# Attention loop of a four-layer graph network: eight pair buffers, rotating PSUM banks, evacuation and add on VectorE

## The chip, the cores and the metric

One core of a Trainium2 chip runs the whole program. The metric is the device time in microseconds; three runs of the kernel before are given, and one execution was also taken by the profiler. The engines are TensorE (PE, with PEld for its weight loads), VectorE (DVE), ScalarE (ACT), GpSimd (POOL) and SyncE (SP, which issues the DMAs).

## The reference

Four graph layers with residual connections work on x (2048 nodes by 256 features) and a sparse 0/1 matrix adj (2048 x 2048). The change touches the first layer alone, graph attention with 8 heads of 32 features:

```python
def _L0_gnn_ref(x, adj, W_w, W_b, a):
    h = (x @ W_w.T + W_b).reshape(Bn, H, D)
    a_src, a_dst = (a[:D, 0], a[D:, 0])
    s_src = jnp.einsum('bhd,d->bh', h, a_src)
    s_dst = jnp.einsum('bhd,d->bh', h, a_dst)
    e = jax.nn.leaky_relu(s_src[:, None, :] + s_dst[None, :, :], negative_slope=0.2)
    e = jnp.where(adj[:, :, None] == 0, jnp.float32(-1000000000.0), e)
    attn = jax.nn.softmax(e, axis=1)
    h_prime = jnp.einsum('ijh,jhd->ihd', attn, h).reshape(Bn, H * D)
    return jax.nn.elu(h_prime)
h = jnp.maximum(_layernorm(x, axis=-1), 0.0)
x = x + _L0_gnn_ref(h, adj, L0_gnn_W_w, L0_gnn_W_b, L0_gnn_a)
```

The other three (a mean over neighbours, five gated steps, a hard attention) follow in the same program and are not edited.

## The kernel before, in words

The program is a row of blocks with a barrier between them: loading, attention_layer, mean_layer, gated_layer, hard_attention_layer. In a block each engine has its own list of instructions, in the order in which it is written in the source; semaphores tie the lists together. Nothing is reordered by a scheduler.

The exponential of a leaky relu is split in two: for an edge (i, j) it is a product of an i-part and a j-part, with one pair of factors where the score s_i + d_j is positive and another where it is not. So a head needs the matrix "edge and positive" times features f (weighted by one factor), less the same matrix times features g, plus the matrix of all edges times g. attention_layer first makes hx (features and scores of all nodes), then runs head by head (n = 0 to 7):

- **mark** (L698 on DVE, L850 on ACT): for each tile j of 128 nodes, 16 in a head, a 128x2048 fp8 matrix of 0 and 1 that says where the score is positive. Two tiles make a pair; a pair p lies in one of four buffers, p modulo 4. ACT marks pairs 0, 2, 3, 5, 7 and DVE pairs 1, 4, 6.
- **keep_edges** (L707, DVE): the pair is masked in place with the adjacency, as 1024 32-bit words.
- **make_f** (L677, L679), **high** (L830 to L832, ACT) and **parts** (L687 to L689): the features f and g of the next head in fp32, their fp16 rounding, and the fp16 remainders, so that a product of fp16 keeps more digits.
- TensorE (L601, L606): for each of 16 tiles j and each of 16 output tiles t one matmul of the pair buffer (132 columns) and one of the adjacency (66 columns), 512 in a head. Results lie in PSUM banks 0 to 5, three output tiles to a bank; every output has two halves (from the high and from the low fp16 parts). The loop is a hardware loop (Fori) of four turns with two heads each, so TensorE branches back three times.
- **evacuate** (L840, ACT): after a head, six copies from PSUM to `sums`, of 396 numbers per partition five times and of 132 once. TensorE may start the next head in a bank when that bank is copied.
- **merge** (L715, L717, L720, DVE; for the last head L796 to L801 on POOL): adds the halves, multiplies by the i-part, adds the two terms into `total`.

Behind the loop, in four groups of four tiles, come **divide** (L756 to L766, DVE), an exponential (L869, L871, ACT), **elu** (L772, DVE), and the addition to x (L808, POOL). The next layer's block begins when all engines are through.

The semaphores of the steps below are edge_made and edge_free (a pair is masked; a pair is used up), fg_used (a head is finished on TensorE), evacuated, merged, hi_made and lo_made.

## Time and profile before

| | |
|---|---|
| three runs, us | 2146.57, 2147.04, 2143.92 (median 2146.57) |
| the profiled execution, its own time | 2144.01 us |
| its span | 2142.2 us |
| mean granted TensorE clock | 0.949 |
| busy: PE, PEld, DVE, ACT, POOL | 1821.1, 1000.6, 1032.5, 875.4, 367.3 us |
| the loop of eight heads, with masks (L707) and marks (L850) | 64 masks of 1220 ns, 80 marks on ACT of 1992 ns |

Busy times are shares of one engine's own time; a matmul's end is modelled, so a busy PE is not a PE at its peak. Start times count from the first instruction. In a row of the timeline, the last bracket gives how long the engine stood idle before the instruction and what released it. Two instructions on one engine overlap a little in these rows: the time from start to start is shorter than the duration.

### The profile page before, as it was taken

To read this page: it belongs to the slowest core of one execution; us is meant where nothing else is said; L and a number is where in the kernel's file an instruction comes from. 1 tells how busy PE (TensorE), PEld (TensorE's weight loads), DVE (VectorE), ACT (ScalarE), POOL (GpSimd) and SP (SyncE) were. 2 spreads that over 40 slices of the span, in tenths; PEclk is the share of its full clock that TensorE was granted. 3 is DMA by queue.
4 is the path that set the end of the run, shared out by engine and by line. 5 is a ranking of instruction groups with operands and counts; after the bars stand their busy time and mean duration, and the time that the engine had idled before them with its cause. 6 is when DMAs were issued, how large, how long until landed. Compare 5 with 4: busy or idle time off the path is not lost. (4 is left out here: it accounts for less than half of the span.)

```text
span 2142.2 us, 35329 instructions
## 1 busy us (share of the span) xinstructions
PE 1821.1 (85%) x14464; PEld 1000.6 (47%) x14464; DVE 1032.5 (48%) x1759; ACT 875.4 (41%) x951; POOL 367.3 (17%) x97
## 2 busy tenths in 40 slices
PE   5268787389899999999999999999999586777776
PEld 4248787345444444444444444444444343444444
DVE  5777777743512221223122212221222769999997
ACT  5648778320211121113111311131112357888887
POOL 1000000300000000000000000000000007999997
PEclk9579999789999999999999999999999788999999
DMA  7511010020000000000000000000000040000000
GB/s 299 186 50 41 23 42 22 1 88 1 3 1 1 1 1 2 1 1 1 2 1 1 1 2 0 1 1 1 1 1 1 15 112 10 6 7 5 5 7 7
DMA packets 17268, 50.81 MB, mean 24 GB/s; under 512 B 3688, under 2 KB 11496, under 8 KB 13800
## 3 DMA queue, kind: packets, MB, share of 16 engines
q1 hardware_dynamic: 17136, 48.85, 6.8%
q8 instruction: 108, 1.77, 0.3%
q14 instruction: 24, 0.20, 0.0%
HBM read 36.91 MB, written 5.64 MB: 20 GB/s over the span
## 5 line engine op out<-in xcount | busy, mean ns | idle before, releaser
L907 PE MATMUL psum<-arena 128*128 128x512 fp8e4 x2816 | 615.2, 380 | 9.6 <-DVE arena L1390 7.5
L1283 PE MATMUL psum<-arena 128*128 128x512 f16 x2160 | 487.0, 380 | 0.0
L907 PEld LDWEIGHTS psum<-arena 128*128 128x128 f16 x2816 | 275.3, 98 | 342.2 <-issue 14.5
L1800 DVE CUSTOM_DVE_ANT_0 arena<-psum,arena 128x1024 f32<-128x1024 f32 x256 | 313.4, 1252 | 28.8 <-issue 22.8
L1283 PEld LDWEIGHTS psum<-arena 128*128 128x128 f16 x2160 | 201.6, 98 | 253.7 <-issue 27.2
L1390 DVE SCALAR_TENSOR_TENSOR arena<-psum,arena 128x512 f16<-128x512 f32 x80 | 55.3, 692 | 458.6 <-ACT arena L1480 458.6
L1847 POOL TENSOR_SCALAR arena<-arena 128x2048 uint8<-128x2048 f32 x48 | 260.6, 5436 | 89.7 <-DVE arena L1800 89.6
L1489 ACT ACTIVATE arena<-psum,arena,scales 128x512 f32<-128x512 f32 x120 | 93.3, 777 | 368.7 <-PE psum L1283 368.7
L1690 PE MATMUL psum<-arena 128*128 128x512 f16 x512 | 154.7, 390 | 93.4 <-DVE arena L1800 90.0
L601 PE MATMUL psum<-arena 128*128 128x132 f16 x2048 | 195.9, 223 | 43.3 <-DVE arena L707 24.6
L403 POOL PARTITION_ALL_REDUCE scales<-scales x5 | 1.8, 364 | 1341.1 <-DVE scales L385 1341.1
L601 PEld LDWEIGHTS psum<-arena 128*128 128x128 fp8e4 x2048 | 189.2, 100 | 47.4 <-issue 45.6
L1480 ACT ACTIVATE arena<-psum 128x512 f16<-128x512 f32 x80 | 47.8, 597 | 386.4 <-PE psum L907 386.4
L606 PE MATMUL psum<-arena 128*128 128x66 f16 x2048 | 195.0, 197 | 2.9 <-issue 2.8
L606 PEld LDWEIGHTS psum<-arena 128*128 128x128 fp8e4 x2048 | 187.1, 98 | 4.0 <-issue 4.0
L1903 ACT ACTIVATE arena<-arena 128x2048 uint8<-128x2048 f32 x80 | 160.3, 2003 | 7.0 <-DVE arena L1800 7.0
L1415 DVE SCALAR_TENSOR_TENSOR arena<-arena 128x512 f32<-128x512 f32 x40 | 27.5, 688 | 273.0 <-ACT arena L1489 273.0
L850 ACT ACTIVATE arena<-arena 128x2048 fp8e4<-128x2048 f32 x80 | 153.2, 1992 | 2.8 <-PE psum L601 2.8
L1894 ACT ACTIVATE arena<-psum 128x1024 uint16<-128x1024 uint16 x128 | 129.6, 1024 | 58.2 <-PE psum L1716 58.2
L1690 PEld LDWEIGHTS psum<-arena 128*128 (+1 forms) x512 | 30.6, 98 | 161.3 <-DVE arena L1800 144.4
L1704 PE MATMUL psum<-arena 128*128 128x64 f16 x2048 | 81.6, 194 | 14.9 <-ACT arena L1894 14.9
L707 DVE TENSOR_TENSOR arena<-arena 128x1024 uint32<-128x1024 uint32 x64 | 76.1, 1220 | 35.9 <-ACT arena L850 35.9
(198 smaller groups left out, 1720.9 us busy)
## 6 DMA issues: line engine op xcount, KB each, us to landing
arena<-in_adj_dram SPq DMA_DIRECT2D x16, 1024.0 KB, 5.9
arena<-s_rows_dram SPq DMA_DIRECT2D x8, 1024.0 KB, 5.0
arena<-arena SPq DMA_DIRECT2D x48, 128.0 KB, 2.3
parts_dram<-arena SPq DMA_DIRECT2D x1, 3392.0 KB, 11.5
arena<-parts_dram SPq DMA_DIRECT2D x1, 3392.0 KB, 13.4
arena<-in_L_WgT_dram SPq DMA_DIRECT2D x1, 2304.0 KB, 14.7
arena<-in_x_dram SPq DMA_DIRECT2D x1, 2048.0 KB, 10.4
out_dram<-arena SPq DMA_DIRECT2D x16, 128.0 KB, 1.7
```

The costliest lines, as they stand in the source:

```text
L601: mm = nc.tensor.matmul(o, buffer[:, t * P:(t + 1) * P], fg[:, u, j, 0:2, :, :].rearrange("p a b v -> p (a b v)"), start=(j == 0 and t % 3 ...
L606: last = nc.tensor.matmul(o[:, 2 * V:4 * V], a_cols[:, j, t * P:(t + 1) * P], fg[:, u, j, 2, :, :].rearrange("p b v -> p (b v)"), start=Fa ...
L850: nc.scalar.activation(pairs[p % RING][:, j % 2, :], s_rep[:, n % 2, :], ACT.Sigmoid, scale=STEEP, bias=small["steep_d"][:, j, n:n + 1], s ...
L907: mm = nc.tensor.matmul(c.psum[:, bank, :], values[:, j, k * P:(k + 1) * P], moving[b // FT][:, j, chunk * CH:(chunk + 1) * CH], start=(j ...
L1283: mm = nc.tensor.matmul(bank, mp[b][:, k, g * P:(g + 1) * P], mov, start=False, stop=(last and n == total))
L1489: nc.scalar.activation(out[:, g % FT, :], c.psum[:, GB + g % 3, :], ACT.Tanh, bias=bias[:, g:g + 1], scale=scale).then_inc(gate_read, 1)
L1690: mm = nc.tensor.matmul(c.psum[:, 2 * half + q, :], qs[:, k % H, bass.ds((2 * i + k // H) * P, P)], ks[:, k % H, col:col + CH], start=True ...
L1704: mm = nc.tensor.matmul(c.psum[:, 6 + u, 2 * HD * h:2 * HD * (h + 1)], marks_t[:, k % 2, t // 2, :, t % 2], values[:, t, h, :, :].rearrang ...
L1800: nc.vector.tensor_tensor_reduce(scores[:, k % 4, at], c.psum[:, 2 * half:2 * half + 2, :].rearrange("p b n -> p (b n)"), mask[:, (k // H) ...
L1847: nc.gpsimd.tensor_scalar(hard[:, n % 4, :], scores[:, n % 4, :], best[:, n % 4, 1:2], None, ALU.is_equal).then_inc(marked_pool, 1)
L1894: nc.scalar.activation(marks_t16[:, n % 2, :], c.psum[:, 4 + n % 2, :].bitcast(U16), ACT.Copy, scale=float(-ONE8 if own else ONE8), bias=f ...
L1903: nc.scalar.activation(hard[:, m % 4, :], scores[:, m % 4, :], ACT.Sign, bias=best[:, m % 4, 1:2], scale=-1.0).then_inc(marked_act, 1)
```

## The change

- The pair buffers become eight, one for each pair of a head, and a mark waits for the use of the same pair one head earlier. `sums`, whose place they take in part, is gone.
- The PSUM banks rotate: head n uses banks (6n + b) modulo 8, so the next head begins in the two banks that the last one didn't use. For fixed addresses TensorE's loop body holds four heads in place of two.
- DVE evacuates: a tensor_reduce over the two halves reads a bank and writes the sum to `both`. ACT has no evacuation any more.
- ACT marks 11 of 16 tiles and DVE 5 (before 10 and 6).
- make_f moves behind the second mask, and its four instructions become two; high becomes one activation of 1056 elements, parts a subtraction and a negated copy.
- The tail has no POOL: the last merge and the addition to x are DVE's. ACT makes relu(-v) and exp of its negative, so that DVE's min falls away.

```diff
-    PAIR_AT = (W0, W0 + 4 * KB, F + 34 * KB, F + 38 * KB)
+    PAIR_AT = (W0, W0 + 4 * KB, F + 34 * KB, F + 38 * KB, F + 42 * KB, F + 46 * KB, W0 + 20 * KB, W0 + 24 * KB)
-    ACT_PAIRS, DVE_PAIRS = (0, 2, 3, 5, 7), (1, 4, 6)
+    PSUM_BANKS = 8
+    def bank_of(n, b):
+        return (BANKS * n + b) % PSUM_BANKS
+    DVE_TILES = (2, 3, 8, 9, 13)
+    ACT_TILES = tuple(j for j in range(NT) if j not in DVE_TILES)
...
-            with pe.Fori(0, H // 2) as i:
-                for u in range(2):
-                    n = 2 * i + u
+            with pe.Fori(0, H // 4) as i:
+                for v in range(4):
+                    n, u = 4 * i + v, v % 2
...
-                            o = c.psum[:, t // 3, 4 * V * (t % 3):4 * V * (t % 3 + 1)]
+                            o = c.psum[:, bank_of(v, t // 3), 4 * V * (t % 3):4 * V * (t % 3 + 1)]
...
+            link(nc.vector.tensor_scalar(e_scaled, e_both, h_scale, None, ALU.mult))
             def make_f(n):
...
-                for g, e in enumerate(("ed", "eg")):
-                    col = small[e][:, :, n:n + 1]
-                    nc.vector.scalar_tensor_tensor(fbuf[:, u, :, g, 0:HD], hx[:, :, n * HD:(n + 1) * HD], h_scale,
-                                                   col.broadcast_to([P, NT, HD]), ALU.mult, ALU.mult).then_inc(f_made, 1)
-                    nc.vector.tensor_scalar(fbuf[:, u, :, g, HD:V], col, WEIGHT_SCALE, None, ALU.mult).then_inc(f_made, 1)
+                nc.vector.tensor_tensor(f_n[:, :, :, 0:HD], h_n, e_scaled[:, :, :, n:n + 1].broadcast_to([P, 2, NT, HD]),
+                                        ALU.mult).then_inc(f_made, 1)
+                nc.vector.tensor_scalar(f_n[:, :, :, HD:V], col, WEIGHT_SCALE, None, ALU.mult).then_inc(f_made, 1)
             def parts(n):
...
-                nc.vector.tensor_tensor(fg[:, u, :, 0, 1, :], f, fg[:, u, :, 0, 0, :], ALU.subtract)
-                nc.vector.tensor_tensor(fg[:, u, :, 1, 1, :], fg[:, u, :, 2, 0, :], g, ALU.subtract)
-                nc.vector.tensor_tensor(fg[:, u, :, 2, 1, :], g, fg[:, u, :, 2, 0, :], ALU.subtract).then_inc(lo_made, 1)
+                nc.vector.tensor_tensor(low, fbuf[:, u], high, ALU.subtract).then_inc(g_lo_made, 1)
+                dve.wait_ge(g_lo_made, n + 1)
+                nc.vector.tensor_scalar(fg[:, u, :, 1, :, :], fg[:, u, :, 2, :, :], -1.0, None, ALU.mult
+                                        ).then_inc(lo_made, 1)
             def mark(n, p):
-                if n * PAIRS + p >= RING:
-                    dve.wait_ge(edge_free, n * PAIRS + p - RING + 1)
+                if n:
+                    dve.wait_ge(edge_free, PAIRS * (n - 1) + p + 1)
...
+            def evacuate(n):
+                dve.wait_ge(fg_used, n + 1)
+                if n:
+                    dve.wait_ge(merged, 2 * n)
+                for b in range(BANKS):
+                    k = min(3, NT - 3 * b)
+                    parts_of = c.psum[:, bank_of(n, b), 0:4 * V * k].rearrange("p (t a v) -> p t v a", a=2, v=V)
+                    nc.vector.tensor_reduce(both[:, 3 * b:3 * b + k].rearrange("p t g v -> p (t g) v"), parts_of, AX_X, ALU.add
+                                            ).then_inc(evacuated, 1)
             def merge(n):
-                nc.vector.tensor_tensor(both, sums[:, :, :, 0, :], sums[:, :, :, 1, :], ALU.add).then_inc(merged, 1)
...
+            evacuate(H - 1)
+            merge(H - 1)
...
-                nc.vector.scalar_tensor_tensor(v_all[:, ts], v_all[:, ts], 0.0, e_all[:, ts], ALU.max, ALU.add
+                nc.vector.scalar_tensor_tensor(v_all[:, ts], e_all[:, ts], -1.0, v_all[:, ts], ALU.add, ALU.max
                                                ).then_inc(elu_made, 1)
+                xg = x[:, ts].rearrange("p t f -> p (t f)")
+                dve.wait_ge(elu_made, g + 1)
+                nc.vector.tensor_tensor(xg, v_all[:, ts].rearrange("p t h v -> p (t h v)"), xg, ALU.add)
...
             def high(n, u):
...
-                nc.scalar.activation(fg[:, u, :, 0, 0, :], f, ACT.Copy)
-                nc.scalar.activation(fg[:, u, :, 1, 0, :], g, ACT.Copy, scale=-1.0)
-                nc.scalar.activation(fg[:, u, :, 2, 0, :], g, ACT.Copy).then_inc(hi_made, 1)
+                if n >= 2:
+                    act.wait_ge(fg_used, n - 1)
+                nc.scalar.activation(fg[:, u, :, 0:3:2, 0, :], fbuf[:, u], ACT.Copy).then_inc(hi_made, 1)
...
             for n in range(H):
                 mark(n, 0)
                 mark(n, 2)
-                if n:
-                    evacuate(n - 1)
                 mark(n, 3)
+                mark(n, 5)
                 if n + 1 < H:
                     high(n + 1, (n + 1) % 2)
-                mark(n, 5)
+                mark(n, 6)
                 mark(n, 7)
-            evacuate(H - 1)
             for g in range(NT // 4):
...
-                nc.scalar.activation(e, e, ACT.Exp).then_inc(exps, 1)
+                nc.scalar.activation(e, v, ACT.Relu, scale=-1.0).then_inc(exps, 1)
                 act.wait_ge(exps, 4 + 2 * g + 1)
-                nc.scalar.activation(e, e, ACT.Copy, bias=-1.0).then_inc(exps, 1)
+                nc.scalar.activation(e, e, ACT.Exp, scale=-1.0).then_inc(exps, 1)
```

The order on VectorE in a head in mid-loop, before: marks are L698, masks L707, the merge of the head before L715 to L720, make_f L677 and L679, parts L687 to L689.

```order
L698 TENSOR_SCALAR arena<-arena 128x2048 x2
L707 TENSOR_TENSOR arena<-arena 128x1024 x3
L715 TENSOR_TENSOR arena<-arena 128x1056
L717 TENSOR_TENSOR arena<-arena 128x1056
L720 TENSOR_TENSOR arena<-arena 128x16x33
L698 TENSOR_SCALAR arena<-arena 128x2048 x2
L707 TENSOR_TENSOR arena<-arena 128x1024 x2
L677 SCALAR_TENSOR_TENSOR arena<-arena 128x16x32
L679 TENSOR_SCALAR arena<-arena 128x16
```

And now: marks L710, masks L719, make_f L687 and L689, the evacuation of the head before L729, its merge L735 and L738.

```order
L710 TENSOR_SCALAR arena<-arena 128x2048 x2
L719 TENSOR_TENSOR arena<-arena 128x1024 x2
L687 TENSOR_TENSOR arena<-arena 128x2x16x32
L689 TENSOR_SCALAR arena<-arena 128x2x16
L719 TENSOR_TENSOR arena<-arena 128x1024
L729 TENSOR_REDUCE arena<-psum 128x198 x5
L729 TENSOR_REDUCE arena<-psum 128x66
L710 TENSOR_SCALAR arena<-arena 128x2048 x2
L719 TENSOR_TENSOR arena<-arena 128x1024 x2
L735 TENSOR_TENSOR arena<-arena 128x1056
L738 TENSOR_TENSOR arena<-arena 128x16x33
```

make_f stands before the third mask, and the six reduces stand where the merge stood, ahead of the marks of tiles 8 and 9.

The order on ScalarE in mid-loop, before: marks L850, evacuation L840, high L830 to L832.

```order
L850 ACTIVATE arena<-arena 128x2048 x8
L840 ACTIVATE arena<-psum 128x396 x5
L840 ACTIVATE arena<-psum 128x132
L850 ACTIVATE arena<-arena 128x2048 x2
L830 ACTIVATE arena<-arena 128x16x33
L831 ACTIVATE arena<-arena 128x16x33
L832 ACTIVATE arena<-arena 128x16x33
```

And now, from the first head on (L835 is high, L845 are marks, with the table load of the first):

```order
L835 ACTIVATE arena<-arena 128x16x2x33
L845 ACT_TABLE_LOAD
L845 ACTIVATE arena<-arena 128x2048 x8
L835 ACTIVATE arena<-arena 128x16x2x33
L845 ACTIVATE arena<-arena 128x2048 x11
```

Nothing that reads PSUM is left between ScalarE's marks, and high stands after eight of the eleven.

## Rows read from the trace of the kernel before

**Rows 1.** Stretches: length, busy us of PE, PEld, DVE, ACT, POOL; TensorE's clock.
```profile
158.10:393.50 235.40, 196.87 (x4096) 191.99 (x4096) 174.40 (x181) 173.22 (x142) 0.00 (x0) 0.95 0.09 30
200.00:205.00 5.00, 1.89 (x43) 1.76 (x41) 1.93 (x3) 5.00 (x4) 0.00 (x0) 1.00 0.00 0
215.00:220.00 5.00, 1.81 (x21) 1.73 (x21) 3.88 (x4) 5.00 (x7) 0.00 (x0) 0.61 0.01 3
```

**Rows 2.** Timeline of TensorE: start us, us, engine line op, [idle before <-releaser].
```profile
158.12 0.27 PE L601 MATMUL psum<-arena 128*128 128x132 f16 x1 [7.85 <-DVE arena L707]
...
186.41 0.22 PE L601 MATMUL psum<-arena 128*128 128x132 f16 x1 [1.62 <-ACT arena L840]
...
218.19 0.27 PE L601 MATMUL psum<-arena 128*128 128x132 f16 x1 [4.03 <-issue]
...
236.91 0.22 PE L601 MATMUL psum<-arena 128*128 128x132 f16 x1 [1.82 <-DVE arena L707]
...
265.49 0.22 PE L601 MATMUL psum<-arena 128*128 128x132 f16 x1 [3.18 <-DVE arena L707]
...
279.14 0.27 PE L601 MATMUL psum<-arena 128*128 128x132 f16 x1 [4.14 <-issue]
...
369.87 0.22 PE L601 MATMUL psum<-arena 128*128 128x132 f16 x1 [1.62 <-ACT arena L840]
...
393.16 0.20 PE L606 MATMUL psum<-arena 128*128 128x66 f16 x1
```

**Rows 3.** Waits from 158 to 396: us in total, times, longest us.
```profile
DVE arena L707 <- ACT arena L850: 35.1, 16, 3.2
```

**Rows 4.** Timeline of VectorE and ScalarE in the third head.
```profile
235.54 1.23 DVE L707 TENSOR_TENSOR arena<-arena 128x1024 uint32<-128x1024 uint32 x1 [3.22 <-ACT arena L850]
...
238.54 2.35 DVE L707 TENSOR_TENSOR arena<-arena 128x1024 uint32<-128x1024 uint32 x2
240.81 2.48 DVE L698 TENSOR_SCALAR arena<-arena 128x2048 fp8e4<-128x2048 f32 x2
...
231.63 15.24 ACT L850 ACTIVATE arena<-arena 128x2048 fp8e4<-128x2048 f32 x8
```

**Rows 5.** Instructions by line and form: busy us, mean ns of one, idle before.
```profile
L717 DVE TENSOR_TENSOR arena<-arena 128x1056 f32<-128x1056 f32 x7 | 8.8, 1258 | 0.2
L720 DVE TENSOR_TENSOR arena<-arena 128x528 f32<-128x528 f32 x7 | 5.0, 709 | 0.2
L646 DVE TENSOR_REDUCE arena<-arena 128x1 f32<-128x1024 f32 x4 | 4.9, 1220 | 0.1
L871 ACT ACTIVATE arena<-arena 128x1024 f32<-128x1024 f32 x4 | 4.2, 1057 | 0.1
L652 DVE TENSOR_REDUCE arena<-arena 128x8 f32<-128x128 f32 x1 | 0.4, 372 | 0.0
L651 DVE TENSOR_REDUCE arena<-arena 128x1 f32<-128x4 f32 x1 | 0.2, 157 | 0.0
```

**Rows 6.** Timeline of ScalarE ahead of the loop.
```profile
149.51 0.67 ACT L830 ACTIVATE arena<-arena 128x528 f16<-128x528 f32 x1 [1.92 <-DVE arena L679]
...
151.28 1.28 ACT L850 ACT_TABLE_LOAD   x1
```

**Rows 7.** Timeline of the tail: VectorE, POOL, and TensorE's first instruction of the next layer.
```profile
402.46 2.23 DVE L756 SCALAR_TENSOR_TENSOR arena<-arena 128x264 f32<-128x264 f32 x4
...
406.65 0.69 DVE L766 TENSOR_SCALAR arena<-arena 128x1024 f32<-128x1024 f32 x1
407.26 1.22 DVE L772 SCALAR_TENSOR_TENSOR arena<-arena 128x1024 f32<-128x1024 f32 x1
408.39 3.78 DVE L756 SCALAR_TENSOR_TENSOR arena<-arena 128x264 f32<-128x264 f32 x4
...
427.04 2.34 POOL L808 TENSOR_TENSOR arena<-arena 128x1024 f32<-128x1024 f32 x1 [1.17 <-DVE arena L772]
...
431.39 0.58 PE L888 MATMUL psum<-arena,pattern 128*34 128x512 fp8e4 x1 [38.04 <-PEq L66]
```

More of the change, by code:

```diff
@@ L461, in attention_layer @@
     small = {}
+    e_both, e_scaled = (c.view(at, [2, NT, H], F32) for at in (q, AT_SP + 30 * KB))
     for n in ("ed", "eg", "es", "et", "neg_d", "u", "tmp", "rden", "steep_d"):
@@ L501, in attention_layer, with tiles_until @@
     BANKS = -(-NT // 3)
-    RING = len(pairs)
     PAIRS = NT // 2
-    ACT_PAIRS, DVE_PAIRS = (0, 2, 3, 5, 7), (1, 4, 6)
+    PSUM_BANKS = 8
[3 more added lines that the diff above has]
+    ACT_TILES = tuple(j for j in range(NT) if j not in DVE_TILES)
     STEEP = 2.0 ** 64
+    def tiles_until(tiles, n, p):
+        return len(tiles) * n + sum(j <= 2 * p + 1 for j in tiles)
     with nc.Block() as block:
@@ L590, in _ @@
                     for j in range(NT):
-                        buffer = pairs[j // 2 % RING][:, j % 2, :]
+                        buffer = pairs[j // 2][:, j % 2, :]
                         if j % 2 == 0:
@@ new lines, in keep_edges @@
+                if not (2 * p in DVE_TILES and 2 * p + 1 in DVE_TILES):
+                    dve.wait_ge(marked_act, tiles_until(ACT_TILES, n, p))
+                nc.vector.tensor_tensor(pairs32[p], pairs32[p], a_cols32[:, p, :], ALU.bitwise_and).then_inc(edge_made, 1)
+            def evacuate(n):
[7 more added lines that the diff above has]
+                                            ).then_inc(evacuated, 1)
@@ L728, in _ @@
                 keep_edges(n, 1)
+                if n + 1 < H:
+                    make_f(n + 1)
                 keep_edges(n, 2)
                 if n:
-                    merge(n - 1)
+                    evacuate(n - 1)
+                else:
+                    dve.wait_ge(mean_summed, 1)
+                    nc.vector.tensor_scalar(mean_h[:, :, 0:HD], c.psum[:, 6, 0:D].rearrange("p (h v) -> p h v", v=HD),
+                                            h_mean, None, ALU.mult).then_inc(evacuated, PSUM_BANKS - BANKS)
+                    nc.vector.memset(mean_h[:, :, HD:V], WEIGHT_SCALE).then_inc(prep, 1)
                 mark(n, 4)
@@ L734, in _ @@
                 keep_edges(n, 4)
-                if n + 1 < H:
-                    make_f(n + 1)
+                if n:
+                    merge(n - 1)
                 mark(n, 6)
@@ L757, in divide @@
                                                    flat, ALU.mult, ALU.add).then_inc(tail, 1)
-                dve.wait_ge(tail, done + 4)
+                dve.wait_ge(tail, 1 + 5 * g + 4)
                 rden = small["rden"][:, ts, :]
@@ L789, in _ @@
             nc.gpsimd.tensor_copy(et2[:, :, :, 1], small["et"]).then_inc(et_spread, 1)
-            def merge(n, first=0, tiles=NT, done=0):
-                at, count = slice(first, first + tiles), 3 * (n + done)
-                if count:
-                    pool.wait_ge(merged, count)
-                pool.wait_ge(evacuated, BANKS * (n + 1) + -(-(first + tiles) // 3))
-                nc.gpsimd.tensor_tensor(both[:, at], sums[:, at, :, 0, :], sums[:, at, :, 1, :], ALU.add).then_inc(merged, 1)
-                pool.wait_ge(merged, count + 1)
-                nc.gpsimd.tensor_tensor(both[:, at], both[:, at], et2[:, at, n, :].unsqueeze(3)
-                                        .broadcast_to([P, tiles, 2, V]), ALU.mult).then_inc(merged, 1)
-                pool.wait_ge(merged, count + 2)
-                nc.gpsimd.tensor_tensor(total[:, at, n, :], both[:, at, 0, :], both[:, at, 1, :], ALU.add).then_inc(merged, 1)
-            for g in range(NT // 4):
-                merge(H - 1, 4 * g, 4, g)
-            for g in range(NT // 4):
-                pool.wait_ge(elu_made, g + 1)
-                xg = x[:, 4 * g:4 * g + 4].rearrange("p t f -> p (t f)")
-                nc.gpsimd.tensor_tensor(xg, v_all[:, 4 * g:4 * g + 4].rearrange("p t h v -> p (t h v)"), xg, ALU.add)
         @block.scalar
```

77 lines of the change are left out of this document (29 added, 48 removed).

## The prediction

> **What bounds the kernel now.** I read three views, in this order. First the table by stretches, to size the part that the change touches: the eight heads take 235.4 us [rows 1], and the tail behind them, up to the next layer, 38.0 (below); nothing else of the 2142.2 us span is edited. In the same rows TensorE's granted clock is what a wait costs beyond itself: 1.00 in the slice 200 to 205, which holds a wait of 3.1 us, and 0.61 in 215 to 220.
>
> Second TensorE's own order of time [rows 2]. The last head begins at 369.87 and its last matmuls at 393.16, with nothing between: with their 0.20 us its end is 393.36, so a head without a wait takes 23.49 us, and eight take 187.9. The loop takes 393.36 - 158.12 = 235.24 us. One turn of the loop (two heads, 218.19 to 279.14) is 60.95 us and shows the 13.97 us above 2 x 23.49 = 46.98: 1.82 and 3.18 before pair 5 of either head (the instruction behind 320 matmuls), 1.62 between its two heads (as at 186.41), and the rest, 7.35 us, belongs to the loop's back edge: 4.14 us of "issue", a few tenths before and after it, and the matmuls at the lower clock level that follow. The first head shows a slow start too: 186.41 less the wait of 1.62 less 158.12 less a wait of 1.82 at its pair 5, as in the third head, is 24.85, 1.4 above 23.49. The terms give 187.9 + 1.4 + 3 back edges of 7.35 + 4 x 1.82 + 3 x 3.18 + 4 x 1.62 = 234.7, which leaves 0.5 of the loop unexplained.
>
> Third the waits [rows 3]. TensorE waits at pair 5 for VectorE's mask, but VectorE was waiting itself: sixteen times, 35.1 us in all, for ScalarE's marks. ScalarE is not short of time either. Its 8 marks take 15.24 us [rows 4], and it idles until features are made. The bound is the order with four buffers: no engine is full, and each is held by another in turn.
>
> **The buffers and the order of the loop.** With eight pair buffers a mark waits only for the same pair of the head before, a whole head earlier, and features are made behind pair 1. So I take the pair-5 waits as gone (4 x 1.82 + 3 x 3.18 = 16.8 us), if both helpers fit within a head. ScalarE then has 11 marks at (15.24 - 0.10) / 8 = 1.89 and one activation of 1056 elements at about 1.08 (1.057 for 1024 [rows 5]): 21.9 us. VectorE has 5 marks at (2.48 - 0.08) / 2 = 1.20 and 8 masks at 2.27 / 2 = 1.14 (238.54 to 240.81, whose two masks show 2.35: 0.08 overlap) [rows 4], 15.1 together; make_f a 1024-element tensor_tensor and a small one, 1.2; parts one of 1056, 1.29, and the negated copy, priced between 0.4 and 1.26; merge 1.26 + 0.71 [rows 5]; and the new evacuation, 4.2 below. That is 24.1 to 24.9, within 25.5, the head forecast below; so the negated copy costs nothing unless VectorE is the bound. What is queued behind the evacuation on VectorE is marks 8 and 9 and mask 3, ready 4.2 + 2.4 + 1.1 = 7.7 us after a head ends; TensorE wants pair 3 only after 3/8 of a head, 8.8 us, plus its own wait. The spread rows on SP's queue are asked for when the marks of two heads before are done, now earlier.
>
> **The loop's turns.** Four heads to a turn leave one back edge of three: 2 x 7.35 = 14.7 us less. The longer body has no cost that I can see here, since a head in straight code shows none [rows 2].
>
> **The evacuation.** Before, a head ends and ScalarE comes when its marks are done; TensorE waits 1.62 for the first bank only. Now VectorE stands ready at the head's end and reads six banks; TensorE has two free ones and needs bank k+2 when reduce k is done. With d for a full bank's reduce and starts d - 0.09 apart (each pair in rows 4 overlaps by about that), the fourth reduce is done 0.14 + d + 3(d - 0.09) after the head, 0.14 more until TensorE sees it, and TensorE has then spent 5 x 0.276 = 1.38 us on five banks (three tiles at 92 ns per pair of matmuls). The wait is 4d - 1.37 us. (0.14 is what lies in rows 2 and 4 between the mask's end, 235.54 + 1.23, and TensorE at 236.91.)
>
> No row shows this reduce: 396 numbers out of PSUM, each read 132 bytes from the one before it, 198 results. Below, a reduce that reads in a line: 1220 ns for 1024 and 157 for 4 make 1.04 ns per element [rows 5], so d = 0.57. Nearest is the one reduce that jumps at every element (L652): 372 ns for 128, (372 - 157) / 124 = 1.73 ns per element, so **d = 0.84**; I take it. Above: L652's surplus of 0.086 us may belong to its 8 results instead, 10.7 ns each; then d = 0.57 + 198 x 0.0107 = 2.7.
>
> The Trainium skill, "Vector Engine (DVE) Microarchitecture Reference", section 5.2 Measured stream behaviour on trn2, says that a source that jumps at every element runs at 1.73 ns per column, and small steps at up to 2.50; the row agrees with the former. Its figures are for SBUF; "Advanced Engine Details and Errata", section PSUM Cachelines, asks for pairs of adjacent elements in PSUM too. By 2.50 ns d would be an estimated 1.14, and the result about 9 us later than mine.
>
> With d = 0.84 a boundary costs 1.98 us. Seven boundaries, of which the one on the back edge is hidden by its 4 us: 6 x 1.98 = 11.9. The loop: 187.9 + 1.4 + 7.35 + 11.9 = 208.6, against 235.2: **-26.7 us**.
>
> **The start.** ScalarE rounded in three activations, 149.51 to the table load at 151.28 [rows 6]; now one of 1.08, while e_scaled and the merged make_f take what the four instructions took. **-0.7 us**.
>
> **The tail.** It was 431.39 - 393.36 = 38.0 us. Now: the semaphore 0.14; five reduces 0.75 apart and one of 132 elements, 0.38, 4.1; merge 1.97 and 0.06 between; four divides without POOL beside them, 4.19 each (402.46 to 406.65; with POOL at work the first four take 3.78 in place of 2.23 [rows 7]), 16.8; four elu steps of 1.25 and an addition to x at 1.14 each, 9.6; and the 2.0 from the last write (427.04 + 2.34) to the next layer. 34.7 in all, **-3.3 us**. ScalarE's relu and exp, 1.06 each, fit behind the 2.4 us of elu(g-1); the table load that is now on the path of the first group fits behind the second divide.
>
> Sum: -26.7 - 0.7 - 3.3 = -30.7, against the profiled execution's 2144.0: 2113.3. The runs shown lie up to 3 us above that execution, their median 2.6; I add half and say **2115**. As a function of d the sum is -55.3 + 29.3 d.
>
> **The rivals.**
> (a) PSUM is read at full rate, d = 0.57: -38.6, 2105 on the profiled time, 2107 here. For it: nothing in the trace jumps in PSUM, so the surplus of L652 may be SBUF's alone. Chance 0.22.
> (b) Jumps cost twice L652's surplus, since the step is shorter: d = 0.15 + 396 x 2.42 ns = 1.11, -22.8, 2122 here. Chance 0.17.
> (c) Slower than before: the surplus goes by results, d = 2.7. The six reduces take 14.2 us a head, VectorE's sum is 34.0 and bounds every head after the first: 25 + 7 x 34.0 = 263, +28; tail +6.6, start -0.7: 2144 + 34 = 2178. It turns slower from d = 55.3 / 29.3 = 1.9 us. Against it: a fixed cost per result would be odd in an engine whose 1056-element tensor_tensor over 32 short rows shows none (1258 ns [rows 5], 1.04 per element). Chance 0.07.
> (d) TensorE's clock falls at every head boundary, as after the back edge. Price: 7.35 less 4.14 less some 0.8 of short stops, 2.4 us, six times, +14.4: 2129. Against it: 1.00 beside a wait of 3.1 us [rows 1]. The Trainium skill, "TensorE: Matmul & The Clock Gate", section A second HAM failure mode: psum-queue depth-cycling, tells of a clock that swings where banks are cycled; here it would do this. Chance 0.03.
> (e) The change does only half of what it says: pair waits stay somewhere in the new order (each 1.8 to 3.2 us, one a head, +14 to +22) or the one back edge costs more. 2130. Chance 0.08.
>
> The forecast has the remaining 0.43. **Range.** 2103 to 2130 leaves out (c) and the ends of (a) and (e), and takes in (b), (d) and the unknown d from 0.5 to 1.35. About 0.2% (4 us) is what a measurement of this kernel can tell from no change. Faster 0.91, within it 0.02, slower 0.07, nearly all of the last from (c).
>
> **What would show it.** The reduce's mean of 840 ns for the wide form; TensorE waiting for it three or four times per boundary, about 2.0 us in sum, and nowhere for the mask after the first; one "issue" gap of 4 us, not three; the loop near 209 us and the tail near 35. Wrong if the reduce is over 1.4 us or below 0.6, if TensorE still waits at pair 5, or if the clock is under 1.00 away from the start and the back edge.

## The result and the profile after

The changed kernel takes **2100.5 us** (median of 4 runs, 2099.1 to 2102.2) against 2146.3 for the one before (4 runs, 2143.9 to 2147.0): a ratio of 0.979, interval 0.978 to 0.980. That is 46 us faster, where 31 were forecast, and 2.5 us below the range. The profiled execution took 2099.7, its span 2097.8, the mean granted clock 0.952.

The stretches of the loop and of the tail, to be read beside [rows 1]; the columns are the same (the stretch, its length, busy time and instructions of PE, PEld, DVE, ACT and POOL, then the granted clock and the DMAs):

```profile
156.80:354.80 198.00, 191.06 (x4096) 187.66 (x4096) 169.25 (x188) 168.78 (x93) 0.00 (x0) 0.97 0.10 35
354.70:385.30 30.60, 0.04 (x1) 0.07 (x2) 28.00 (x45) 9.82 (x10) 0.00 (x0) 0.56 0.00 0
200.00:205.00 5.00, 5.00 (x117) 5.00 (x114) 4.46 (x5) 5.00 (x4) 0.00 (x0) 1.00 0.02 3
205.00:210.00 5.00, 4.66 (x94) 4.17 (x91) 4.19 (x8) 5.00 (x3) 0.00 (x0) 1.00 0.01 3
255.00:260.00 5.00, 2.33 (x27) 2.14 (x28) 5.00 (x8) 5.00 (x3) 0.00 (x0) 0.60 0.02 3
```

The loop is 198 us long, the tail 30.6. The slice 205 to 210 holds a head boundary and stays at 1.00, the upper of the clock's two levels (2.4 GHz; the other is 1.2); 255 to 260 holds the one back edge, and there it falls, as in [rows 1].

A boundary in TensorE's order of time, the answer to [rows 2] (start, duration, engine, line, operation; in brackets the idle time and its releaser):

```profile
206.08 0.22 PE L609 MATMUL psum<-arena 128*128 128x132 f16 x1
...
206.53 0.22 PE L609 MATMUL psum<-arena 128*128 128x132 f16 x1 [0.19 <-DVE arena L729]
...
206.71 0.22 PE L609 MATMUL psum<-arena 128*128 128x132 f16 x1
...
207.00 0.22 PE L609 MATMUL psum<-arena 128*128 128x132 f16 x1
...
207.18 0.22 PE L609 MATMUL psum<-arena 128*128 128x132 f16 x1
...
207.48 0.22 PE L609 MATMUL psum<-arena 128*128 128x132 f16 x1
...
207.66 0.22 PE L609 MATMUL psum<-arena 128*128 128x132 f16 x1
...
207.96 0.22 PE L609 MATMUL psum<-arena 128*128 128x132 f16 x1
```

Undisturbed, these starts follow each other every 0.089 us. Four times the step is longer: 0.45, 0.29, 0.30 and 0.30, which less 4 x 0.089 is a wait of 0.98 us. (This boundary is a typical one; the first of the loop waits 1.5.) The bracket shows 0.19 of it. Three waits have no bracket at all, because a matmul's row ends, by a modelled duration, 0.22 us after its start, far past the start of the next one. **A short wait of a pipelined engine is read from start to start, not from brackets.** The prediction took its waits from brackets, and its "head without a wait" of 23.49 us held four hidden ones of 0.12 us each and the modelled end of its last matmul: 256 undisturbed steps take 22.8.

So I counted the loop of every kernel in this way: 2048 pairs of matmuls at 0.0892 us are 182.7; a step that is longer is put down to the wait in it, and the rest to steps at the lower clock. The column "pair 5" holds short waits before pair 6 too: of the 19.0 us of before, 17.9 are at pair 5 and 1.1 at pair 6 (seven of 0.15). A row's parts add up to its loop within 0.6 us. Each row is one execution, and the executions of one kernel differ by up to 6 us (b3: 2121.9 to 2128.2). All in us; x and b are the kernels of the next section.

| kernel | loop, first to last start | pair 5 | head boundaries | back edges | lower clock |
|---|---|---|---|---|---|
| before | 235.0 | 19.0 | 9.0 | 16.8 | 7.6 |
| after | 197.6 | 0 | 6.6 | 4.6 | 3.7 |
| x1, one turn of eight heads | 191.8 | 0 | 7.4 | 0 | 1.7 |
| x2, four pair buffers | 218.4 | 0 | 18.2 | 4.8 | 12.2 |
| x9, four, evacuation first | 201.3 | 0 | 9.8 | 4.6 | 4.1 |
| x3, fixed banks | 200.9 | 0 | 11.0 | 4.4 | 2.8 |
| x4, also two heads a turn | 215.9 | 0 | 7.4 | 16.2 | 9.4 |
| x5, late features | 207.9 | 0 | 15.2 | 4.6 | 5.3 |
| x8, each reduce twice | 219.7 | 0 | 20.5 | 4.6 | 11.3 |
| x11, one turn, bank order | 184.7 | 0 | 0.2 | 0 | 1.7 |
| b1, before in one turn | 228.2 | 19.8 | 15.6 | 0 | 9.6 |
| b3, before, early features | 217.4 | 0 | 9.1 | 14.5 | 11.0 |
| b4, b3 in one turn | 205.0 | 0 | 15.6 | 0 | 6.5 |

What a boundary costs on the back edge is in that column; with one turn it moves to the boundaries.

The groups of VectorE and ScalarE that answer to [rows 5] (line, engine, operation, form and count; busy time and mean ns; idle time before):

```profile
L729 DVE TENSOR_REDUCE arena<-psum 128x198 f32<-128x396 f32 x40 | 19.8, 561 | 25.1 <-PE psum L614 25.1
...
L835 ACT ACTIVATE arena<-arena 128x1056 f16<-128x1056 f32 x8 | 9.0, 1121 | 5.9 <-PE psum L614 3.8 <-DVE arena L689 2.0
L779 DVE SCALAR_TENSOR_TENSOR arena<-arena 128x264 f32<-128x264 f32 x16 | 6.8, 486 | 0.1
...
L699 DVE TENSOR_SCALAR arena<-arena 128x1056 f16<-128x1056 f16 x8 | 3.5, 435 | 0.3
```

The disputed reduce takes **0.561 us**, not 0.84: 1.4 ns for each of 396 elements with its fixed part, what the rows gave for a reduce that reads in a line. The two halves lie 33 words apart in PSUM, and that costs nothing. The prediction had named a reduce below 0.6 us as a sign that it is wrong.

The chief waits of the loop (engine, line, what was waited for; total, times, longest):

```profile
DVE arena L729 <- PE psum L614: 25.1, 7, 10.0
...
PE psum L609 <- DVE arena L719: 7.4, 1, 7.4
...
PE psum L609 <- DVE arena L729: 5.2, 7, 3.5
...
DVE arena L719 <- ACT arena L845: 3.0, 4, 2.5
```

TensorE waits for a mask (L719) once, before the first head. VectorE, which waited 35.1 us for marks [rows 3], now waits for TensorE: the loop is bound by its matmuls. VectorE's tail, to be read beside [rows 7]:

```profile
354.72 2.68 DVE L729 TENSOR_REDUCE arena<-psum 128x198 f32<-128x396 f32 x6 [10.02 <-PE psum L614]
...
363.08 1.70 DVE L779 SCALAR_TENSOR_TENSOR arena<-arena 128x264 f32<-128x264 f32 x4
...
366.65 1.23 DVE L792 SCALAR_TENSOR_TENSOR arena<-arena 128x1024 f32<-128x1024 f32 x1
367.91 1.22 DVE L796 TENSOR_TENSOR arena<-arena 128x1024 f32<-128x1024 f32 x1
```

Six reduces take 2.68 where 4.1 were forecast; four scalar_tensor_tensors 1.70, where the row taken as free of POOL (402.46) had 2.23.

### The profile page after: what moved, and what is told of

It reads as the page before. It is cut to its first block and busy times, and to the rows that moved or that the text cites. A ratio compares the mean times of both kernels' runs of the same rounds, so it can differ in the third digit from the quotient of the medians.

```text
span 2097.8 us, 35267 instructions
## 1 busy us (share of the span) xinstructions
PE 1814.8 (87%) x14464; PEld 996.3 (47%) x14464; DVE 1025.9 (49%) x1771; ACT 868.4 (41%) x895; POOL 349.3 (17%) x81
## 5 line engine op out<-in xcount | busy, mean ns | idle before, releaser
L900 PEld LDWEIGHTS psum<-arena 128*128 128x128 f16 x2816 | 275.4, 98 | 342.3 <-issue 14.7
L609 PE MATMUL psum<-arena 128*128 128x132 f16 x2048 | 190.2, 221 | 13.4 <-DVE arena L719 7.4
L609 PEld LDWEIGHTS psum<-arena 128*128 128x128 fp8e4 x2048 | 186.1, 99 | 16.9 <-issue 16.9
L614 PE MATMUL psum<-arena 128*128 128x66 f16 x2048 | 189.5, 195 | 0.7 <-issue 0.7
L614 PEld LDWEIGHTS psum<-arena 128*128 128x128 fp8e4 x2048 | 185.1, 97 | 0.9 <-issue 0.9
L845 ACT ACTIVATE arena<-arena 128x2048 fp8e4<-128x2048 f32 x88 | 167.8, 1994 | 5.3 <-PE psum L609 5.3
L1683 PEld LDWEIGHTS psum<-arena 128*128 (+1 forms) x512 | 30.7, 98 | 162.5 <-DVE arena L1793 146.1
L1709 PEld LDWEIGHTS psum<-ident,arena 128*128 128x128 f16 x1024 | 68.2, 99 | 31.5 <-POOL arena L1840 6.1
## 6 DMA issues: line engine op xcount, KB each, us to landing
arena<-in_L_WgT_dram SPq DMA_DIRECT2D x1, 2304.0 KB, 14.7
```

What stands on the lines that cost most here:

```text
L609: mm = nc.tensor.matmul(o, buffer[:, t * P:(t + 1) * P], fg[:, u, j, 0:2, :, :].rearrange("p a b v -> p (a b v)"), start=(j == 0 and t % 3 ...
L614: last = nc.tensor.matmul(o[:, 2 * V:4 * V], a_cols[:, j, t * P:(t + 1) * P], fg[:, u, j, 2, :, :].rearrange("p b v -> p (b v)"), start=Fa ...
L845: nc.scalar.activation(pairs[p][:, j % 2, :], s_rep[:, n % 2, :], ACT.Sigmoid, scale=STEEP, bias=small["steep_d"][:, j, n:n + 1], saturate ...
L900: mm = nc.tensor.matmul(c.psum[:, bank, :], values[:, j, k * P:(k + 1) * P], moving[b // FT][:, j, chunk * CH:(chunk + 1) * CH], start=(j ...
L1683: mm = nc.tensor.matmul(c.psum[:, 2 * half + q, :], qs[:, k % H, bass.ds((2 * i + k // H) * P, P)], ks[:, k % H, col:col + CH], start=True ...
```

## The experiments

The eleven changed kernels of the table ran and two more (x6, x7), each beside runs of the kernel before on the same chip. The medians of the kernel before lie between 2144.4 and 2146.3 us, so the kernels are compared by their ratios and by stretches of their traces (the table). A loop that is said to be longer or shorter is one trace against another.

**x1: all eight heads in one turn.** What does a back edge cost, and is its gap a wait for the evacuation?

```diff
-            with pe.Fori(0, H // 4) as i:
-                for v in range(4):
+            with pe.Fori(0, H // 8) as i:
+                for v in range(8):
```

> The changed kernel with all eight heads in one turn of TensorE's loop, so that no back edge is left. Theory (a back edge costs a gap of 3.7 us, 0.9 near it and some 2.2 us of matmuls at the lower clock level, and hides one head boundary of 0.9 us): the loop is 6 us shorter, about 2094.5 us, one boundary more of 0.9 us. Rival (the trace names VectorE's reduce L729 as the releaser of the 3.50 us gap at 256.98: the gap is a wait for the evacuation, not for the branch): under 1.5 us shorter, and the gap of 3.5 us is still there at the fifth head.

Measured: 2095.6, ratio 0.976 (0.974 to 0.978). The loop is 5.8 us shorter. The slice of the fifth head's start, which had 0.60, and TensorE's waits:

```profile
255.00:260.00 5.00, 4.63 (x95) 4.26 (x94) 5.00 (x9) 5.00 (x4) 0.00 (x0) 1.00 0.01 2
```

```profile
PE psum L609 <- DVE arena L729: 1.8, 7, 0.5
```

The longest bracket for the evacuation falls from 3.5 us to 0.5: the gap was the back edge's own, though the row names L729, because that semaphore happened to come last. A longer body has no price here.

**x2: four pair buffers, all else new.** The prediction took the pair-5 waits as gone "with eight pair buffers".

```diff
-                        buffer = pairs[j // 2][:, j % 2, :]
+                        buffer = pairs[j // 2 % 4][:, j % 2, :]
...
-                if n:
-                    act.wait_ge(edge_free, PAIRS * (n - 1) + p + 1)
+                if n * PAIRS + p >= 4:
+                    act.wait_ge(edge_free, n * PAIRS + p - 3)
```

(and so in the marks and masks of VectorE)

> The changed kernel with four pair buffers in place of eight (pair p in buffer p modulo 4), the rest as changed. Theory (the buffers made the waits at pair 5 go, which take 19.0 us of start-to-start time in the kernel before): 10 to 20 us slower than the changed kernel, TensorE waits for a mask in every head. Rival (features made early and 11 marks to 5 made them go, the buffers little): within 3 us.

Measured: 2122.1, ratio 0.989 (0.987 to 0.991); the loop is 20.8 us longer, but not one wait is at a pair. They are at the head boundaries. VectorE, TensorE and the stretches after:

```profile
210.79 1.23 DVE L719 TENSOR_TENSOR arena<-arena 128x1024 uint32<-128x1024 uint32 x1 [0.25 <-ACT arena L845]
211.94 2.47 DVE L729 TENSOR_REDUCE arena<-psum 128x198 f32<-128x396 f32 x5
```

```profile
212.65 0.22 PE L609 MATMUL psum<-arena 128*128 128x132 f16 x1 [2.41 <-DVE arena L729]
```

```profile
210.00:215.00 5.00, 2.54 (x36) 2.29 (x32) 4.36 (x9) 4.54 (x3) 0.00 (x0) 0.81 0.01 3
...
240.00:245.00 5.00, 4.95 (x76) 4.73 (x74) 2.67 (x6) 1.67 (x1) 0.00 (x0) 0.66 0.00 0
```

The third mask of the next head stands in front of the evacuation on VectorE. Its mark waits on ScalarE for a buffer that the old head still uses, so the mask is late and the evacuation behind it: TensorE waits 2.4 us for a bank, and its clock falls besides (12.2 us in all, where after has 3.7).

**x9: x2 with the evacuation ahead of that mask.**

```diff
-                keep_edges(n, 2)
...
+                keep_edges(n, 2)
                 if not n:
```

> Like x2_four_buffers, but the evacuation stands ahead of the third mask on VectorE. Theory (with four buffers the third mask waits for a mark that waits for pair 6 of the head before; the reduces are queued behind it and start 1.4 us after they could, and the wait of 2.4 us then pulls the clock down): the wait at a boundary falls to about 1 us, the granted clock stays at 1.00 there, 12 to 19 us faster than x2_four_buffers, 2104 to 2110. Rival (four buffers make TensorE wait wherever it is): the wait moves to a mask, within 5 us of x2_four_buffers.

Measured: 2106.9, ratio 0.982 (0.981 to 0.984). The order on VectorE is turned round, and TensorE's wait falls from 2.41 to 0.94, beside a clock of 1.00:

```profile
207.18 2.67 DVE L729 TENSOR_REDUCE arena<-psum 128x198 f32<-128x396 f32 x6
209.77 1.22 DVE L719 TENSOR_TENSOR arena<-arena 128x1024 uint32<-128x1024 uint32 x1
```

```profile
207.89 0.22 PE L609 MATMUL psum<-arena 128*128 128x132 f16 x1 [0.94 <-DVE arena L729]
```

17.1 of the 20.8 us come back. What is left to eight buffers is 3.7 us; the rest was one instruction's place in a queue. (No run has eight buffers and the evacuation first, so what that order is worth beside eight buffers isn't known.)

**x5: make_f behind the merge again.**

```diff
-                if n + 1 < H:
-                    make_f(n + 1)
...
+                if n + 1 < H:
+                    make_f(n + 1)
```

> The changed kernel with make_f back behind the fifth mask, where it stood before. Theory (eight buffers give ScalarE a head of slack): under 1.5 us slower. Rival (ScalarE idled 51.8 us for the features in the kernel before, so the early place is what counts): 5 to 15 us slower.

Measured: 2112.4, ratio 0.984 (0.983 to 0.987), the loop 10.3 us longer: my theory fell, the rival held. ScalarE idles for the features, its marks come late, then the third mask, then the evacuation, as in x2:

```profile
ACT arena L835 <- DVE arena L689: 26.2, 6, 5.6
...
PE psum L609 <- DVE arena L729: 14.4, 7, 3.6
```

Four of its boundaries hold a bank wait of 2.6 us from start to start, as x2's do, but the clock falls behind two of them only. The boundary in the first of these slices (3.2 us of waits in sum) leaves it at 1.00; the one just ahead of the third (3.0) does not:

```profile
205.00:210.00 5.00, 2.51 (x50) 2.14 (x47) 3.58 (x6) 5.00 (x4) 0.00 (x0) 1.00 0.01 3
210.00:215.00 5.00, 4.95 (x111) 4.83 (x110) 5.00 (x7) 4.58 (x3) 0.00 (x0) 1.00 0.01 3
235.00:240.00 5.00, 4.95 (x73) 4.75 (x74) 5.00 (x8) 5.00 (x3) 0.00 (x0) 0.66 0.00 0
```

**b3: the kernel before, with make_f early and nothing else.**

```diff
+                if n + 1 < H:
+                    make_f(n + 1)
...
-                if n + 1 < H:
-                    make_f(n + 1)
```

> The kernel before with make_f behind the second mask and nothing else. Theory (four buffers bound the order): the waits at pair 5 fall by less than half of their 19 us, 0 to 8 us faster than the kernel before. Rival (ScalarE's idle time for the features, 51.8 us, was the cause of those waits): 12 to 19 us faster.

Measured: 2125.0, ratio 0.990 (0.988 to 0.992), the loop 17.6 us shorter. With four buffers, ten marks on ScalarE and its own evacuation all pair-5 waits are gone; the one wait for a mask is that before the first head:

```profile
PE psum L601 <- DVE arena L707: 7.8, 1, 7.8
```

With four buffers it was enough to move the features. But x5, with late features and eight buffers, has no wait at pair 5 either (there ScalarE also evacuates nothing, and the marks are split 11 to 5). So early features are enough for this wait, and so is the rest of the change without them. The gain is less than the 19.0 us of waits and the 2.3 that the back edges cost less here, since the lower clock takes 3.4 more.

**x3: fixed PSUM banks.**

```diff
-        return (BANKS * n + b) % PSUM_BANKS
+        return b
```

> The changed kernel without the rotation: every head in banks 0 to 5, the loop still four heads a turn. Theory: a head boundary then waits for the fifth reduce before the fifth bank: 0.14 + 0.56 + 4 x 0.48 + 0.14 less 4 x 0.268 for four banks = 1.69 us, where it is 0.93 now; six boundaries make 4.6 us, about 2105. Rival (two free banks hide the reduces altogether and without them the whole 2.7 us of six reduces shows): 10 us or more.

Measured: 2106.5, ratio 0.982 (0.980 to 0.984). The boundaries cost 4.4 us more, where 4.6 were expected, the loop 3.3. The traced execution took 2102.7, the fastest of its four, so the medians lie 6 us apart where the traces lie 3.

**x4: fixed banks and two heads a turn**, so that three back edges are there again.

```diff
-            with pe.Fori(0, H // 4) as i:
+            with pe.Fori(0, H // 2) as i:
```

> Like x3_fixed_banks, but two heads a turn as before, three back edges in place of one. Theory: each further back edge costs 7.6 us (4.2 gap, 1.4 near it, 2.0 of slow clock, as in the kernel before) and hides a boundary of 1.69: 5.9 us each, 11.8 us above x3_fixed_banks. Rival (the gap is a wait for the evacuation): within 3 us of x3_fixed_banks.

Measured: 2119.9, ratio 0.987 (0.985 to 0.990). The loop is 15.0 us longer than x3's: two back edges. 6.6 of these are the lower clock, more than the 3.9 that went with two back edges between before and after. Part of that may be the choice of traces: x3's is of its fastest execution and x4's of its slowest (2120.9), and the medians differ by 13.4, near the 11.8 expected. In the traces the granted clock is 0.86 over the 12 us from 258, around x3's one back edge, and 0.57, 0.72 and 0.72 over 12 us around x4's three; after has 0.72 around its own. Why one back edge brings more of the lower clock than another stays open.

**b1: the kernel before in one turn** (x1's edit). Does the gain of the back edge stand alone?

> The kernel before with all eight heads in one turn of the loop and nothing else. Theory: three back edges of 7.6 us go and three boundaries of about 2 us come back: 17 us faster than the kernel before, about 2129. Rival (the gap belongs to the evacuation): under 4 us faster.

Measured: 2137.9, ratio 0.996 (0.995 to 0.997): the loop is 6.8 us shorter, not 17. The back edges' 16.8 are gone, but boundaries cost 6.6 more, since in straight code each pays its wait, and the lower clock costs 2.0 more in place of 6 less:

```profile
205.00:210.00 5.00, 5.00 (x81) 5.00 (x79) 4.73 (x5) 4.99 (x3) 0.00 (x0) 0.66 0.58 197
290.00:295.00 5.00, 4.04 (x61) 4.08 (x62) 4.94 (x6) 5.00 (x3) 0.00 (x0) 0.66 0.15 39
305.00:310.00 5.00, 5.00 (x90) 5.00 (x88) 4.91 (x5) 3.00 (x2) 0.00 (x0) 0.74 0.01 3
```

No branch is near: waits at pair 5 and at the boundaries alone take the clock down. And not every time: four heads here have a wait of 3.3 us (3.28 to 3.35) at pair 5, and the clock falls at three; the kernel before has three such waits, and it falls at none.

**b4: b3 and b1 together.**

> The kernel before with make_f early and one turn of eight heads: four buffers, ScalarE's evacuation, banks 0 to 5 and POOL's tail stay. Theory (with the waits at pair 5 gone, the boundaries alone, 1.8 us each, leave the clock at 1.00, and no back edge is left): the loop is 182.7 + 7 x 1.8 + 1.7 = 197 us, as short as the changed kernel's 197.6, and the whole about 2106, the rest being the tail. Rival (a boundary of 1.8 us lowers the clock by itself, some 1.5 us each): the loop is 207 us, about 2116.

Measured: 2112.8, ratio 0.985 (0.983 to 0.986), the loop 205.0, between theory and rival. All seven boundaries have the same wait of 1.6 us for the copy (2.2 from start to start), and the clock falls behind three of them only:

```profile
185.00:190.00 5.00, 5.00 (x69) 4.73 (x70) 4.04 (x5) 5.00 (x7) 0.00 (x0) 0.68 0.01 3
210.00:215.00 5.00, 3.42 (x67) 3.06 (x65) 3.45 (x5) 5.00 (x9) 0.00 (x0) 1.00 0.01 3
```

The second row holds such a wait at 1.00. What decides it is open.

Beside x1, the changed kernel in one turn, b4 lacks eight buffers, the rotation, VectorE's evacuation and the new split of the marks. Its loop is 13.2 us longer (205.0 against 191.8): 8.2 at the boundaries and 4.8 of lower clock. x3 and x9 give two of these parts (3.3 us of loop for the rotation, 3.7 for the buffers with another order); VectorE's evacuation and the split were not tried alone.

**x7: six reduces of known shape, timed by themselves** in SBUF ahead of the loop; they are additional work. 396 elements in a line (L680) and in the evacuation's form (L681); 128 to one result (L682), and to 8 (L683) in short steps, and 128 with a jump of 272 words at each (L684).

```diff
+            link(nc.vector.tensor_reduce(tried[:, 198:396], flat[:, 0:396].rearrange("p (t a v) -> p t v a", a=2, v=V), AX_X, ALU.add))
...
+            link(nc.vector.tensor_reduce(tried[:, 397:405], flat[:, 0:128].rearrange("p (x a) -> p x a", a=16), AX_X, ALU.add))
+            link(nc.vector.tensor_reduce(tried[:, 405:406], hx[:, :, D:D + H].rearrange("p t h -> p h t"), mybir.AxisListType.XY, ALU.add))
```

> The changed kernel with six more tensor_reduces ahead of the loop, each from SBUF: (1) 396 numbers in adjacent pairs, (2) 396 numbers in jumps of 33 words and 198 results, (3) 128 numbers in a line and one result, (4) 128 in a line and 8 results, (5) 128 numbers in jumps of 272 words and one result, (6) 128 numbers in 16 rows of 8, 16 results. Theory (L652's surplus belongs to the jumps, and in PSUM jumps are free): 0.56, 0.84 to 1.1, 0.28, 0.28, 0.37, 0.28 us. Rival (it belongs to the results, and PSUM alone is free of it): (1) and (2) alike and over 1.5 us, (4) 0.37, (5) 0.28.

Measured, in a single execution (2105.4 with them):

```profile
147.38 0.57 DVE L680 TENSOR_REDUCE arena<-arena 128x198 f32<-128x396 f32 x1
147.99 0.57 DVE L681 TENSOR_REDUCE arena<-arena 128x198 f32<-128x396 f32 x1
148.60 0.29 DVE L682 TENSOR_REDUCE arena<-arena 128x1 f32<-128x128 f32 x1
148.92 0.29 DVE L683 TENSOR_REDUCE arena<-arena 128x8 f32<-128x128 f32 x1
149.24 0.37 DVE L684 TENSOR_REDUCE arena<-arena 128x1 f32<-128x128 f32 x1
```

This closes the question of d. L652's surplus belongs to its jumps (0.37 against 0.29), not to its results (8 cost what 1 costs, and so do 16, at 0.29), which ends rival (c); and alternating between two runs 33 words apart is free in SBUF too, so the value of rival (a) was right and its reason, that PSUM alone is free of the surplus, was not. For this row (2) theory and rival both missed. The Trainium skill, "Vector Engine (DVE) Microarchitecture Reference", section 5.2 Measured stream behaviour on trn2, says both: 1.73 ns for a hop at every element, and, a few lines on, that a read which alternates between two regions (16 KiB apart there), with one word written for two read, ran at full rate. The second is this kernel's form but for the distance, and the rows agree, at 33 words; the prediction used only the first. The line on pairs of adjacent PSUM elements, which stands beside one on matmuls in the Trainium skill, "Advanced Engine Details and Errata", section PSUM Cachelines, does not show in this VectorE read: 0.561 us for 396.

**x8: every reduce twice.** The evacuation repeats its work, so that a boundary's price can be read against its duration.

```diff
+                    twice(nc.vector.tensor_reduce(into, parts_of, AX_X, ALU.add))
                     nc.vector.tensor_reduce(into, parts_of, AX_X, ALU.add).then_inc(evacuated, 1)
```

> The changed kernel with every evacuating reduce issued twice, the second behind the first. Theory (a head boundary waits for the fourth reduce: 0.14 + first done + three more starts + 0.14 less five banks): 1.15 and starts 1.07 apart give 3.3 us where it is 0.93 now, 2.4 more at six boundaries, 14 us, and 3.3 in the tail: 17 us slower. Rival (the reduces lie beside TensorE's work and only VectorE's busy sum counts, 22.5 us of 23.85): 6 heads x 2.2 us and the tail, more than 14 but spread as waits for masks. Or they are hidden: under 6 us.

Measured: 2125.3, ratio 0.990 (0.987 to 0.992). Two reduces are 1.09 us from start to start:

```profile
210.57 0.57 DVE L731 TENSOR_REDUCE arena<-psum 128x198 f32<-128x396 f32 x1 [1.54 <-PE psum L614]
...
211.66 0.56 DVE L731 TENSOR_REDUCE arena<-psum 128x198 f32<-128x396 f32 x1
```

Boundaries rose by 13.9 us where the formula asks for 14.2, the tail by 3.4 against 3.3. The formula for the wait is right. Theory said 17 us slower, and the medians say 25: the lower clock took 7.6 us that nobody had foreseen, with 0.91 and then 0.75 in the two slices from 210 and 215, at a plain boundary. No single wait in it is over 1.0 us; four in a row make 3.3.

**x6: POOL adds to x in the tail.**

```diff
-                nc.vector.tensor_tensor(xg, v_all[:, ts].rearrange("p t h v -> p (t h v)"), xg, ALU.add)
...
+                nc.gpsimd.tensor_tensor(xg, v_all[:, 4 * g:4 * g + 4].rearrange("p t h v -> p (t h v)"), xg, ALU.add)
```

> The changed kernel with the addition to x given back to POOL in the tail. Theory (POOL beside VectorE slows VectorE's two-input instructions and takes 2.3 us for what VectorE does in 1.2): the tail is 0.5 to 3 us longer. Rival (the four additions of 1.14 us leave VectorE's path): 3 to 4 us shorter.

Measured: 2102.4, ratio 0.980 (0.978 to 0.981); the tail is 4.0 us longer, more than theory's 3. The whole time can't tell it: the ratios of x6 and of the changed kernel (0.979, 0.978 to 0.980) overlap. VectorE and POOL in the tail:

```profile
366.08 1.23 DVE L785 TENSOR_TENSOR arena<-arena 128x1024 f32<-128x1024 f32 x1
367.26 1.23 DVE L792 SCALAR_TENSOR_TENSOR arena<-arena 128x1024 f32<-128x1024 f32 x1
368.41 3.79 DVE L779 SCALAR_TENSOR_TENSOR arena<-arena 128x264 f32<-128x264 f32 x4
```

```profile
368.58 2.51 POOL L813 TENSOR_TENSOR arena<-arena 128x1024 f32<-128x1024 f32 x1 [220.69 <-DVE arena L792]
```

Four operations that take 1.70 alone take 3.79 beside POOL's one, and POOL's takes twice what VectorE needs for the same addition (1.22). Work given to POOL here costs VectorE more than it saves.

**x11: one turn, and the first two tiles of a head done bank by bank.** Each bank then gets its two tiles' matmuls before the next bank is asked for, so the banks are wanted half as fast.

```diff
+                    steps = [(j, t) for b in range(BANKS) for j in (0, 1) for t in range(3 * b, min(3 * b + 3, NT))]
+                    steps += [(j, t) for j in range(2, NT) for t in range(NT)]
+                    for j, t in steps:
```

> The changed kernel with one turn of eight heads, and with TensorE taking both tiles of the first pair bank by bank (j = 0 and 1 in bank b, then the next bank), so that it has 1.07 us of work in its two free banks and 0.54 in each further one, against reduces that are done 0.84 us after the head's end and 0.48 apart. Theory: no wait is left at the boundaries: 7 x 0.9 = 6 us less than x1_one_turn, about 2089.5. Rival (the 0.93 at a boundary is the drain of the last matmuls and the semaphores, not the reduces): within 2 us of x1_one_turn.

Measured: **2090.7** (5 runs, 2088.3 to 2091.6), ratio 0.974 (0.973 to 0.976), the fastest of all:

```profile
157.40:342.30 184.90, 184.87 (x4096) 184.64 (x4096) 169.14 (x187) 168.15 (x93) 0.00 (x0) 0.99 0.10 37
```

```profile
PE psum L609 <- DVE arena L719: 7.3, 1, 7.3
```

TensorE's only wait is the one before the first head; L729 is in no wait of it. The loop is 184.7 us over a floor of 182.7, and the difference is nearly all the first head's slow start (1.7).

## Why the prediction was wrong in size

Direction, mechanism and places were right: no wait at pair 5 or for a later mask, one back edge, three or four waits per boundary, a clock of 1.00 away from start and back edge. Sizes were not. The change, part by part (us, start to start in the two traces; the forecast's sum has 0.6 more, what its model of before left unexplained):

| term | forecast | measured |
|---|---|---|
| pair-5 waits | -16.8 | -19.0 |
| two back edges, with the clock | -14.7 | -16.1 |
| head boundaries | +5.4 | -2.4 |
| start | -0.7 | -0.5 |
| tail | -3.3 | -7.4 |
| span | -30.7 | -44.4 |

- **The failed step is d.** "Nearest is the one reduce that jumps at every element (L652) ... d = 0.84; I take it." It measured 0.561. By the prediction's own 29.3 us per us of d this is 29.3 x 0.28 = 8.2 us, the larger part of the miss; x7 shows why L652 was the wrong neighbour (a jump of 272 words in one stream, not two running streams side by side), and x8 that the formula around d holds. Rival (a) had the right value and gave 2107. It would not have reached 2100.5 either; the other terms below are needed for that.
- **Waits read from brackets** came out small. The pair-5 waits were 17.9 and not 16.8, and 1.1 more at pair 6 had no bracket; the boundaries of before were 9.0 and not 4 x 1.62 = 6.5; a head took 182.7 / 8 = 22.8 at full clock and not 23.49. On the other side, six boundaries of after cost 6.6, 1.1 each, where the formula gives 0.87. All together this hid 3.3 us (2.2 and 2.5, less 1.4), and two back edges gave 1.4 more than 14.7.
- **The tail's "free" row.** "Four divides without POOL beside them, 4.19 each (402.46 ...)": POOL's merge was still at work there, until 403.6:

```profile
402.07 0.96 POOL L798 TENSOR_TENSOR arena<-arena 128x264 f32<-128x264 f32 x1
```

x6 shows what POOL does to this line (3.79 for 1.70). Four groups at 2.23 - 1.70 = 0.53 are 2.1 us; the six reduces' 1.4 belong to the 8.2 of d. Of the tail's 7.4 us, x6 gives the addition to x 4.0; the last merge on VectorE, its evacuation and the removed min were not tried apart.
- **The pair-5 waits**: that they go was right, and the size nearly; the reason asked for too much. The text gave them to eight buffers and early features together. b3 ends them with early features and four buffers, x5 has none with late features and eight buffers. x2 and x5 show that both parts matter at another place, the boundary, where a late mask holds up the evacuation. "If both helpers fit within a head" was right: VectorE is busy for 169.3 of 198 us.
- **The loop's turns** were right: x1 5.8 us for one back edge. But b1 shows that such a gain need not come when the waits stay: the waits behind it come out, and the clock with them.
- **Rival (d)**, a clock that falls at each boundary, did not come: 1.00 at waits of 1.0 us a boundary. But the argument against it, 1.00 beside a wait of 3.1 us [rows 1], was no argument: in b1 the same wait at the same place (3.28 us) is followed by 0.66. That the clock stayed up was in part luck of the size: at 1.75 us in x3 it never fell, at 2.2 in b4 it fell at three boundaries of seven, at 3 in x5 at two of four, and at 2.7 and more in x2 and in x8 at each. The Trainium skill, "TensorE: Matmul & The Clock Gate", section A second HAM failure mode: psum-queue depth-cycling, describes a clock that swings when TensorE idles shortly between groups of matmuls; the traces of x2 and x8 agree, that of after does not.
- **The range** ended at 2103, just below (a), and held next to nothing for the other errors; nearly all had one sign.

The terms measured sum to -45.4; the rest of the span, which nobody edited, took 1.0 us longer.

What is not settled: why equal waits bring the clock down at three boundaries of seven in b4, at two of four in x5, and why one back edge costs more clock than another. No run separates this, and the "lower clock" column holds what comes of it.

## What to carry to other kernels

Read the waits of a pipelined engine from start to start; brackets leave out those shorter than an instruction's modelled length. On an engine that serves another, put what frees the other's buffers ahead of anything that may itself wait: with four buffers that one place was worth 17 us, where eight buffers without it gave 3.7 more. And before a bank's turn-round is made faster, see whether the order of the tiles can ask for the banks more slowly; it took the last 7 us out of the loop.
